# Key and query taps moved from TensorE to ScalarE and VectorE, and a second buffer for the gated output

### What is the reference?

```python
q = silu(causal_conv(x @ Wq.T, q_conv_w))     # 4 taps, 256 columns; k likewise
v = silu(causal_conv(x @ Wv.T, v_conv_w))     # 4 taps, 512 columns
decay = exp(-exp(A_log) * softplus(x @ Wa.T + dt_bias))
kn, qn = k / (norm(k) + 1e-6), q / (norm(q) + 1e-6)      # by head, 32 columns
S = tanh(d_t * S + kn * (v_t - S kn));  Sq = S qn;  out = Sq * Sq * sigmoid(Sq)   # by step
out = out * rsqrt(mean(out * out) + 1e-5) * o_norm_w * sigmoid(x @ Wg.T)          # by head, 64 columns
y = out @ Wo.T
```

### What does the change do?

Keys and queries are projected without taps (`u`, 4 matmuls a chunk), one chunk ahead. ScalarE copies `u` to SBUF, with the last three columns of the chunk before as a pad, and scales PSUM by the last tap; VectorE adds the other three taps in PSUM, 12 instructions a chunk. On VectorE values 2 and 3 go behind the normalised keys and queries, and both ahead of the taps. In the outputs `o` gets two buffers, VectorE computes the first half of `y` and GpSimd the second, and transposes run one block ahead of the output projection.

```diff
-        cq, ck, cv = sb("pr_cq", [P, TAPS, KD]), sb("pr_ck", [P, TAPS, KD]), sb("pr_cv", [P, TAPS, VD])
+        cv, taps = sb("pr_cv", [P, TAPS, VD]), sb("pr_taps", [P, 2, HH, TAPS])
+        u = sb("pr_u", [P, 2, 4, (PAD + PCH) * B])
...
-        NW = 7 + 2 * J
+        NW = 5 + 2 * HH + 2 * J
+        CONV = 4 * (TAPS - 1)
...
-            for dst, src, n in ((cq, w["q_conv_w"], KD), (ck, w["k_conv_w"], KD), (cv, w["v_conv_w"], VD)):
-                sp.dma_start(dst[:, :, :], bc(src.unsqueeze(0), P, TAPS, n)).then_inc(weights_in, 16)
+            sp.dma_start(cv[:, :, :], bc(w["v_conv_w"].unsqueeze(0), P, TAPS, VD)).then_inc(weights_in, 16)
+            for a, src in enumerate((w["q_conv_w"], w["k_conv_w"])):
+                for h in range(HH):
+                    sp.dma_start(taps[:, a, h, :], src[:, h * P:(h + 1) * P].rearrange("t p -> p t"),
+                                 allow_slow_non_contiguous=True).then_inc(weights_in, 16)
...
+            pool.memset(u[:, 0, :, 0:PAD * B], 0.0)
...
             def body(post, mid, pre):
                 if mid:
-                    act.wait_ge(kq_ps, mid.count())
+                    act.wait_ge(conv_done, mid.count(CONV))
                     act.activation(sg[:, :, :], ps[:, 0:4, :], ACT.Sigmoid).then_inc(kq_sig, 1)
                     value_sigmoid(mid, 0)
...
                     act.wait_ge(ss_ps, mid.count())
                     act.activation(root[:, :], ps[:, SS, :], ACT.Sqrt).then_inc(root_ready, 1)
                     value_sigmoid(mid, 2)
+                    value_sigmoid(mid, 3)
+                if pre:
+                    if post:
+                        act.wait_ge(conv_done, post.count(CONV))
+                    if mid:
+                        act.activation(u[:, pre.slot, :, 0:PAD * B], u[:, mid.slot, :, PCH * B:(PAD + PCH) * B], ACT.Copy)
+                    act.wait_ge(u_ps, pre.count())
+                    act.activation(u[:, pre.slot, :, PAD * B:(PAD + PCH) * B], ps[:, 0:4, :], ACT.Copy).then_inc(u_ready, 1)
+                    act.wait_ge(u_ready, pre.count())
+                    for n in range(4):
+                        act.activation(ps[:, n, :], ps[:, n, :], ACT.Copy,
+                                       scale=taps[:, n // HH, n % HH, TAPS - 1:TAPS]).then_inc(last_tap, 1)
+                if mid:
                     upper_parts(mid, 1)
-                    value_sigmoid(mid, 3)
                     upper_parts(mid, 2)
                     act.wait_ge(du_ready, mid.count())
                     act.activation(de[:, :, :], de[:, :, :], ACT.Exp, scale=-1.0).then_inc(de_ready, 1)
...
-            for c, m, n in ((cq, wq, KD), (ck, wk, KD), (cv, wv, VD)):
-                nc.vector.tensor_tensor(c[:, :, :], c[:, :, :], bc(m[:, :].unsqueeze(1), P, TAPS, n), ALU.mult)
+            dve.wait_ge(consts_ready, 1)
+            nc.vector.tensor_tensor(cv[:, :, :], cv[:, :, :], bc(wv[:, :].unsqueeze(1), P, TAPS, VD), ALU.mult)
...
+            def apply_tap(pre, tap):
+                for n in range(4):
+                    if tap == 0:
+                        dve.wait_ge(last_tap, pre.count(4, n + 1))
+                    else:
+                        dve.wait_ge(conv_done, pre.count(CONV, 4 * (tap - 1) + n + 1))
+                    nc.vector.scalar_tensor_tensor(out=ps[:, n, :], in0=u[:, pre.slot, n, tap * B:(tap + PCH) * B],
+                                                   scalar=taps[:, n // HH, n % HH, tap:tap + 1], in1=ps[:, n, :],
+                                                   op0=ALU.mult, op1=ALU.add).then_inc(conv_done, 1)
...
                     link(nc.vector.tensor_scalar(inv[:, :], root[:, :], 1e-6, None, ALU.add))
                     nc.vector.reciprocal(inv[:, :], inv[:, :]).then_inc(inv_ready, 1)
-                    values(mid, 2)
-                    values(mid, 3)
...
                                                     ALU.mult).then_inc(kq_ready, 1)
+                    values(mid, 2)
+                    values(mid, 3)
+                if pre:
+                    apply_tap(pre, 0)
+                    apply_tap(pre, 1)
+                if mid:
                     dve.wait_ge(ln_ready, mid.count())
                     link(nc.vector.scalar_tensor_tensor(out=du[:, :, :], in0=du[:, :, :], scalar=0.0, in1=de[:, :, :],
                                                         op0=ALU.max, op1=ALU.add))
@@ -1326,6 +1358,8 @@
                         last = nc.vector.tensor_scalar(du[:, h, :], du[:, h, :], a_exp[:, h:h + 1], None, ALU.mult)
                     last.then_inc(dl_ready, 1)
                     link.end()
+                if pre:
+                    apply_tap(pre, 2)
...
             def body(post, mid, pre):
                 if mid:
-                    pe.wait_ge(z_ready, mid.count())
-                    for n, (c, h) in enumerate(((cq, 0), (cq, 1), (ck, 0), (ck, 1))):
-                        for tap in range(TAPS):
-                            last = nc.tensor.matmul(ps[:, n, :], c[:, tap, h * P:(h + 1) * P],
-                                                    zc[:, mid.slot, tap * B:(tap + PCH) * B],
-                                                    start=(tap == 0), stop=(tap == TAPS - 1))
-                    last.then_inc(kq_ps, 1)
                     if post:
                         pe.wait_ge(kq_ready, post.count(4))
                     for h in range(HH):
                         last = nc.tensor.matmul(ps[:, D0 + h, :], wa_rep[:, h, :, :].rearrange("p j n -> p (j n)"),
                                                 zc[:, mid.slot, PAD * B:(PAD + PCH) * B], start=True, stop=True)
                     last.then_inc(d_ps, 1)
+                    if post:
+                        pe.wait_ge(v_ready, post.count(NV))
                     values(mid, 0)
                     values(mid, 1)
                     pe.wait_ge(kq_sq, mid.count())
@@ -1367,6 +1396,15 @@
                                                 sq[:, n, :], start=True, stop=True)
                     last.then_inc(ss_ps, 1)
                     values(mid, 2)
+                if pre:
+                    pe.wait_ge(z_ready, pre.count())
+                    if mid:
+                        pe.wait_ge(kq_silu, mid.count())
+                    for n, (m, h) in enumerate(((wq, 0), (wq, 1), (wk, 0), (wk, 1))):
+                        last = nc.tensor.matmul(ps[:, n, :], m[:, h * P:(h + 1) * P], zc[:, pre.slot, PAD * B:(PAD + PCH) * B],
+                                                start=True, stop=True)
+                    last.then_inc(u_ps, 1)
+                if mid:
                     values(mid, 3)
                     pe.wait_ge(inv_ready, mid.count())
...
-        o, eg, y = sb("po_o", [P, NT, VD]), sb("po_eg", [P, NT, VD]), sb("po_y", [P, 2, NT, VD])
...
+        ND = NT // 2
         sq_v = sq_d.rearrange("(h b j) t v -> b h t j v", h=HH, j=J)
+
+        def scaled(eng, n, t0, t1):
+
+            return eng.tensor_tensor(y[:, n.slot, t0:t1, :].rearrange("p n (h v) -> p (n h) v", v=RV),
+                                     o[:, n.slot, t0:t1, :].rearrange("p n (h v) -> p (n h) v", v=RV),
+                                     bc(rms[:, t0:t1, :].rearrange("p n h -> p (n h)").unsqueeze(2), P, (t1 - t0) * RH, RV),
+                                     ALU.mult)
...
+            pool.sem_inc(y_ready, 1)
 
             def body(post, mid, pre):
                 if mid:
+                    if post:
+                        pool.wait_ge(y_ready, post.count() + 1)
                     pool.wait_ge(ss_ready, mid.count())
                     power(pool, rms[:, :, :], ssum[:, :, :], minus_half[:, :, :]).then_inc(rms_ready, 1)
                     pool.wait_ge(rms_ready, mid.count())
                     pool.wait_ge(oe_ready, mid.count())
-                    pool.tensor_tensor(y[:, mid.slot, :, :].rearrange("p n (h v) -> p (n h) v", v=RV),
-                                       o[:, :, :].rearrange("p n (h v) -> p (n h) v", v=RV),
-                                       bc(rms[:, :, :].rearrange("p n h -> p (n h)").unsqueeze(2), P, NT * RH, RV),
-                                       ALU.mult).then_inc(y_ready, 1)
+                    scaled(pool, mid, ND, NT).then_inc(y_ready, 1)
...
-                    act.activation(o2[:, :, :], o[:, :, :], ACT.Square).then_inc(o2_ready, 1)
+                    act.activation(o2[:, :, :], o[:, mid.slot, :, :], ACT.Square).then_inc(o2_ready, 1)
                 if post:
                     for tb in range(NT):
...
                     if post:
                         dve.wait_ge(y_ready, post.count())
-                    nc.vector.tensor_tensor(o[:, :, :], s[:, mid.slot, :, :], e[:, :, :], ALU.mult).then_inc(o_ready, 1)
-
+                    nc.vector.tensor_tensor(o[:, mid.slot, :, :], s[:, mid.slot, :, :], e[:, :, :], ALU.mult).then_inc(o_ready, 1)
+                if post:
+                    dve.wait_ge(rms_ready, post.count())
```

(38 more changed lines are left out.)

### What did one profiled run look like?

One profiled execution on the slowest core, in us unless ns is written; L12 is line 12 of the kernel. 1 busy time (PEld: TensorE's weight loads), 2 busy tenths in 40 slices (PEclk: granted clock), 3 DMA queues, 4 the chain that ended last, 5 costly groups with the idle time before them and its releaser, 6 DMA issues. The chain is left out here.

```text
span 6203.8 us, 115383 instructions
## 1 busy us (share of the span) xinstructions
PE 4962.9 (80%) x33372; PEld 2668.6 (43%) x33372; DVE 4498.0 (73%) x7147; ACT 3580.9 (58%) x6392; POOL 3993.3 (64%) x3147
## 2 busy tenths in 40 slices
PE   5777777677776699959999999999999956667777
PEld 2333333245554233324444444444444434545554
DVE  6999999778987444437777777777777743368987
ACT  5666666423333365647777777777777744423333
POOL 5666666545553222229999999999999955444544
PEclk9999999988888799979999999999999987678888
DMA  0000000000000233331111111111111124200000
GB/s 14 7 7 7 7 9 7 15 11 10 11 12 17 87 89 89 89 112 29 30 31 30 31 40 30 31 29 31 41 29 31 29 57 93 69 16 14 10 14 7
DMA packets 564262, 205.12 MB, mean 33 GB/s; under 512 B 405880, under 2 KB 533050, under 8 KB 563514
## 3 DMA queue, kind: packets, MB, share of 16 engines
q1 hardware_dynamic: 561410, 194.55, 12.7%
q10 hardware_dynamic: 2304, 4.22, 0.2%
HBM read 110.51 MB, written 92.07 MB: 33 GB/s over the span
## 5 line engine op out<-in xcount | busy, mean ns | idle before, releaser
L1509 POOL TENSOR_TENSOR rc_faded<-rc_state,rc_dc 128x768 f32<-128x768 f32 (+1 forms) x2048 | 2125.7, 1059 | 142.7 <-ACT rc_state L1602 27.1
L1542 DVE TENSOR_TENSOR rc_arg<-rc_faded,rc_ps 128x768 f32<-128x768 f32 (+1 forms) x2048 | 1398.1, 683 | 597.6 <-PE rc_ps L1633 597.6
L1602 ACT ACTIVATE rc_state<-rc_arg 128x768 f32<-128x768 f32 (+1 forms) x2048 | 1177.7, 621 | 554.5 <-DVE rc_arg L1542 554.5
L302 POOL TENSOR_TENSOR ss_prod<-ss_state,ss_c_all 128x512 f32<-128x512 f32 x512 | 646.4, 1281 | 409.3 <-ACT ss_c_all L325 331.0
L1633 PE MATMUL rc_ps<-rc_delta,rc_kt 32*128 32x256 f32 x8192 | 735.1, 428 | 184.3 <-DVE rc_delta L1532 110.0
L690 POOL TENSOR_TENSOR f_pv<-f_s,f_v 128x2048 f32<-128x2048 f32 x128 | 576.9, 4507 | 256.3 <-ACT f_s L729 256.1
L1624 PE MATMUL rc_ps<-rc_state,rc_kq 128*32 128x256 f32 x8208 | 654.4, 391 | 0.5 <-ACT rc_state L1602 0.5
L955 PE MATMUL f_ps<-f_qk,f_ident 128*128 128x256 f32 x2048 | 574.4, 443 | 97.9 <-DVE f_qk L835 95.1
L416 DVE TENSOR_TENSOR_SCAN ss_state<-ss_dA,ss_ps 128x512 f32<-128x512 f32 x512 | 619.8, 1213 | 0.5
L955 PEld LDWEIGHTS f_ps<-f_qk,f_ident 128*128 128x128 f32 x2048 | 448.8, 225 | 236.2 <-DVE f_qk L835 157.2
L1642 PE MATMUL rc_ps<-rc_ident 128*128 128x128 f32 x3072 | 547.5, 301 | 0.0
(11 more groups left out here) (251 smaller groups left out, 8209.7 us busy)
## 6 DMA issues: line engine op xcount, KB each, us to landing
sq_d<-rc_delta SPq DMA_DIRECT2D x2048, 8.0 KB
rc_vc<-v_d SPq DMA_DIRECT2D x408, 64.0 KB, 2.4
v_d<-pr_parts SPq DMA_DIRECT2D x384, 64.0 KB
po_s<-sq_d SPq DMA_DIRECT2D x128, 128.0 KB, 3.3
rc_kc<-k_d SPq DMA_DIRECT2D x35, 256.0 KB, 2.6
rc_qc<-q_d SPq DMA_DIRECT2D x35, 256.0 KB, 2.9
rc_dc<-d_d SPq DMA_DIRECT2D x34, 256.0 KB, 3.2
f_xt<-x SPq DMA_DIRECT2D x32, 256.0 KB, 2.9
```

Of the source, the lines that this page charges most:

```text
L302: pool.tensor_tensor(prod[:, k % RP, :], state[:, k % RS, :], c_all[:, n % RC, :], ALU.mult).then_inc(prod_ready, 1)
L1509: pool.tensor_tensor(faded[:, h, c0:c1].rearrange("p (g v) -> p g v", v=RV), state[:, h, c0:c1].rearrange("p (g v) -> p g v", v=RV), bc(dc ...
L1542: nc.vector.tensor_tensor(arg[:, h, c0:c1].rearrange("p (b w) -> p b w", b=n), faded[:, h, c0:c1].rearrange("p (b w) -> p b w", b=n), ps[: ...
L1602: act.activation(state[:, h, COLS[p][0]:COLS[p][1]], arg[:, h, COLS[p][0]:COLS[p][1]], ACT.Tanh).then_inc(state_ready, 1)
```

### How long did it take before?

| what | value |
|---|---|
| median of 3 runs | 6194.75 us |
| profiled execution, and its span | 6205.51 us, 6203.8 us |
| projections, 2106 to 2727 us: busy PE, DVE, ACT, POOL | 557.37, 284.85, 380.46, 155.41 us; granted clock 0.94 |
| outputs, 5095 to 5428 us: busy PE, DVE, ACT, POOL | 223.71, 117.19, 143.34, 176.01 us; granted clock 0.70 |
| projections: ScalarE idle before zc (L1249), 15 times | 21.4 us, ended by the load of zb |
| projections: DVE multiply of 128x512 from PSUM (L1284) | 671 ns, 64 times |
| outputs: y on GpSimd (L1756) | 3618 ns, 16 times |
| outputs: o, its square, the reduce (L1797, L1775, L1800) | 2293, 1904, 2286 ns |
| outputs: sigmoid and square of s (L1768, L1769) | 1902, 1900 ns |
| outputs: first and last xn (L1811), 16 of them | 5120.2, 5424.9 us |

### What was expected?

In the projections a ring of SP's stores and load and ScalarE's queue was taken as a bound as tight as TensorE. 6195 + 125 (projections) - 65 (outputs) = 6255 us; predicted 6250 us, range 6180 to 6320.

### Did it help?

Slower: a run takes 1.1% more time than it did.

The changed kernel takes 6262.71 us (median of 4; 6257.62 to 6267.6), the one before 6196.84 us beside it: ratio 1.0107 (95% interval 1.0089 to 1.0124), some 66 us slower.

The account below looks back on a forecast made before the run.

Parts of the forecast that it names:

- the ring was as tight as TensorE before: Projections: the loop of SP's stores and load and ScalarE's queue takes 39.5 us, the whole chunk period, as tight as TensorE.
- the ring grows by 4.8 us of ScalarE's work and some 4 us of waiting for values 3: Projections: u copy, four scalings and pad copy, plus waiting for values 3, lengthen each chunk by about 8 us.
- VectorE's twelve taps fit beside this: Projections: VectorE's twelve taps, about 0.7 us each, fit beside the loop of stores, load and ScalarE's queue.
- +125 us in the projections: Projections: the chunk period grows by about 8 us, 16 times, adding 125 us.
- -65 us in the outputs: Outputs: two o buffers and split y shorten a batch from a mean of 20 us by 4 us, 16 times.
- the other side: Projections: slack at the columns' load leaves only +35 us; outputs give 80 back: 6150 us; faster by over 0.2%, chance 0.17.

### Why was the prediction right, and where its terms were off?

The prediction was that the change is slower by some 60 us (6250 us, 6180 to 6320), since the projections lose more than the outputs gain. The changed kernel took 6262.71 us against 6196.84.

**The main cause.** In the projections a ring sets the time of a chunk: GpSimd finishes the last bf16 part of the values, SyncE issues 24 stores (12.36 us) and only then the load of the next columns, ScalarE turns the columns and works down its in-order queue to the last part, and so round again. The change took work away from TensorE, which wasn't the only bound, and put work of ScalarE and a wait of ScalarE into the ring. Chunks went from 39.57 to 48.64 us apart. Three runs, each with one edit to the changed kernel, show it: with ScalarE's four scalings left out the kernel took 6224.18 us (-38.5), with the fourth block of values (values 3) ahead of u on TensorE, which takes ScalarE's wait away, 6201.79 us (-61), and with the load ahead of the stores 6193.91 us (-69).

**Step: the ring was as tight as TensorE before.** Right. With only the load moved ahead of the stores, the kernel before took 6158.99 us (ratio 0.9938), 37 us less, more than the 22 us that ScalarE idled there. The ring and TensorE were not two separate bounds: ScalarE's wait for the columns stood ahead of the inverse norms that TensorE waits for. With the load moved, TensorE's idle time before its matmuls on those norms fell by 16.4 us (53.9 to 37.5) and the matmuls took 22.5 us less (89.5 to 67.0), together the 38.9 us by which 15 chunks became shorter; the granted clock of the chunks rose from 0.95 to 0.99.

**Step: the ring grows by 4.8 us of ScalarE's work and some 4 us of waiting for values 3.** Right in kind, a little small: chunks are 9.07 us further apart, where about 8 was forecast, and one chunk of the trace has 4.5 us of pad, copy and scalings and 4.91 us of waiting. I had reckoned 7 us from the columns to values 3, with passes of 0.44 us; values 3 were there 8.6 us after u began. TensorE had idled for 4.45 us just before: the first four passes of u took 3.48 us, at a granted clock of 0.54 (near the lower of the clock's two levels, 1.2 GHz), the next four 1.88 us, at 1.00 (the upper, 2.4 GHz). Over the stage the granted clock fell from 0.94 to 0.79. So the work that left TensorE was repaid in part as slower passes: 24 of 32 passes a chunk at 0.44 us are 168 us in 16 chunks, and TensorE's busy time fell by 133 (578.15 to 445.57).

**Step: VectorE's twelve taps fit beside this.** Right: with eight of the twelve multiply-adds of a chunk left out the kernel took 6259.12 us, no clear difference from the 6257.62 to 6267.6 of the changed kernel.

**Step: +125 us in the projections.** Too small. With the outputs changed alone the kernel took 6109.80 us, so by the medians the projections cost 153 us. The two profiled executions differ by 142.7 us in span, the rest is within the spread of the runs. Of the 142.7 us 15 spacings are some 136 us, and some 7 us are in the recurrence, whose code is the same: from its first load to its last store it takes 2307.6, 2307.8 and 2309.3 us in the three kernels with the projections of before, and 2311.2 to 2315.3 in the six with the new ones (2314.5 in the changed kernel). Why is open, and with one trace of each it is not shown that the projections are the cause.

**Step: -65 us in the outputs.** Too small as well: with the outputs changed alone the kernel took 88 us less. The path was the one forecast, VectorE's half of y, the transposes with their copies, the next sigmoid and square, and o; its size was not. I took 16 us a batch at the granted clock of before (0.70) and 14 at the full clock; it took 14.97, at 0.82. That makes 15 x 5.34 = 80 us, and the first batch comes from its inverse root to its final sum in 16.3 us in place of 25.4, which the forecast did not have. The two terms were off by 28 and 23 us to opposite sides, and it is luck that the sum (6255 us) came within 8 us and the forecast within 13.

**What would have brought it to the other side** was named as slack at the load. There was none, neither before nor after: ScalarE idled 22 us for the columns before and 57.3 after. But the ring is not all that costs: with the early load and two buffers for the parts ScalarE has next to no wait on DMA left (2.5 us for the columns), and the kernel still takes 6190.74 us with 44.28 us a chunk, where the kernel before with the early load takes 36.98. There ScalarE waits 103.3 us for TensorE's values. I had expected 6150 us of that run, since I subtracted both waits and did not ask which wait comes next.

### What carries over to other kernels?

Before taking work from a busy engine, look for the loops that go through a DMA queue: a store issued ahead of a load on one queue ties the next chunk's input to the last chunk's output. While such a ring sets the time, what is put on the way costs its full length in every chunk (ScalarE's scalings: 2.39 us of work, 2.35 us a chunk), although no engine is busy for 60% of the stage, and what stands beside it costs nothing (VectorE's taps). The remedy was order: a load ahead of the stores gave 69 us here and 37 us in the kernel before, one block of matmuls ahead of another 61 us here by itself; the two together were not run. When two waits of one in-order queue are to be removed, don't add them up: the second may only uncover the next.

### What did the runs show of the hardware that was not expected?

Half of y takes GpSimd 1.90 us by itself, but 3.74 us when VectorE is on two-input work in SBUF, and VectorE is held as well (timeline of the changed kernel, two batches; some lines are left out):

```profile
5273.21 1.90 POOL L1758 TENSOR_TENSOR po_y<-po_o,po_rms 128x1024 f32<-128x1024 f32 x1
5273.59 3.67 DVE L1844 TENSOR_TENSOR po_o<-po_s,po_e 128x2048 f32<-128x2048 f32 x1 [1.62 <-ACT po_s L1816]
5277.18 1.21 DVE L1758 TENSOR_TENSOR po_y<-po_o,po_rms 128x1024 f32<-128x1024 f32 x1
...
5333.37 2.29 DVE L1844 TENSOR_TENSOR po_o<-po_s,po_e 128x2048 f32<-128x2048 f32 x1 [1.62 <-ACT po_s L1816]
...
5333.69 3.74 POOL L1758 TENSOR_TENSOR po_y<-po_o,po_rms 128x1024 f32<-128x1024 f32 x1
...
5335.58 2.93 DVE L1758 TENSOR_TENSOR po_y<-po_o,po_rms 128x1024 f32<-128x1024 f32 x1
```

GpSimd came first at 5273.21 and kept its 1.90 us; VectorE's product o, otherwise 2.29 us, took 3.67: the 1.52 that were left of GpSimd's 1.90, then 2.15, near its own length. At 5333.37 VectorE came first and kept its 2.29 us; GpSimd's half took until 5337.43, some 1.8 us behind VectorE's end at 5335.66, and VectorE's half of y, started at 5335.58, ended at 5338.51, 1.1 us behind GpSimd. In these two batches they take turns by whole instructions, and in the second the two halves of y did not run at once on the two engines.

The Trainium skill, "SBUF — State Buffer", section "SBUF: two separate sides", says this of a VectorE operation with two SBUF inputs against a GpSimd operation that reads SBUF: whichever starts first has the shared ports for its whole instruction, and the other blocks. The trace agrees: 1.90 then 2.15 us in the one order, 2.29 then 1.8 in the other; the one that came first kept its own length both times.
